# A two-layer graph network in float32 on one core: the bias of the neighbour product moves from a TensorE row to VectorE

### What does this kernel compute?

```python
h = jnp.maximum(_layernorm(x, axis=-1), 0.0)
x = x + _L0_gnn_ref(h, edge_weight, ..., src, dst)     # filter network on edges, sum per node, two products
h = jnp.maximum(_layernorm(x, axis=-1), 0.0)
x = x + _L1_gnn_ref(h, edge_index, W_self, b_self, W_neigh, b_neigh)
```

```python
out = x @ W_self.T + b_self
neigh = x[col] @ W_neigh.T + b_neigh
agg = jax.ops.segment_sum(neigh, row, num_segments=n)
return out + agg / jnp.clip(count, 1.0, None)[:, None]
```

### Which lines change?

The neighbour product is called without a bias number, so its 128x512 bias row and its weight load are no longer issued. `hidden_out` is moved from ScalarE to VectorE, where it stands after `edge_hots` and ahead of `message`, and it becomes an addition of the PSUM bank and the broadcast `bneigh` instead of a copy. It waits for the same two semaphores, and signals the same one.

```diff
+                    def hidden_out(j, par):
+                        dve.wait_ge(n_neigh, j + 1)
+                        if not at_first(j, 2):
+                            dve.wait_ge(h1_stored[par], half_count(j, par, 16) - 16)
+                        nc.vector.tensor_tensor(h1s[:, par, :, :], neigh_ps[:].rearrange("p (t c) -> p t c", t=QT),
+                                                bneigh[:].unsqueeze(1).broadcast_to([P, QT, C]), ALU.add).then_inc(n_hn, 1)
...
                         if there(s - 17):
                             edge_hots(s - 17, odd)
+                        if there(s - 12):
+                            hidden_out(s - 12, even)
                         if there(s - 3):
                             message(s - 3, odd)
...
-                    def hidden_out(j, par):
-                        act.wait_ge(n_neigh, j + 1)
-                        if not at_first(j, 2):
-                            act.wait_ge(h1_stored[par], half_count(j, par, 16) - 16)
-                        nc.scalar.activation(flat(h1s, par), neigh_ps[:], ACT.Copy).then_inc(n_hn, 1)
...
                         if there(s - 18):
                             rows_out(s - 18, even)
-                        if there(s - 12):
-                            hidden_out(s - 12, even)
                         if there(s - 11):
                             evacuate(s - 11, nhT[:], turn_ps[:], n_turned, n_neigh, n_hT, ACT.Relu)
...
-                            product(s - 11, neigh_ps, nhT, wneigh, 3, n_hT, n_hn, n_neigh)
+                            product(s - 11, neigh_ps, nhT, wneigh, None, n_hT, n_hn, n_neigh)
```

### What did one profiled run look like?

How to read it: one execution, slowest core, us unless ns; L and a number is a source line. 1 busy time by engine, 2 the same in 40 slices (tenths; PEclk the granted TensorE clock), 3 DMA queues, 4 the chain that set the end, 5 groups by cost and what they waited for, 6 DMA issues and landing times. The chain is left out here.

```text
span 1882.0 us, 49986 instructions
## 1 busy us (share of the span) xinstructions
PE 1690.9 (90%) x13254; PEld 1271.4 (68%) x13254; DVE 1418.4 (75%) x4622; ACT 1133.3 (60%) x2713; POOL 1119.4 (59%) x938
## 2 busy tenths in 40 slices
PE   2659679999999999999999999999999738888997
PEld 1223256777777777777777777777777628888897
DVE  8989647877787778777877777777777517777886
ACT  1007678877777777777777777777774303333333
POOL 5980144366666666666666666666653545566675
PEclk8769769999999999999999999999999859999999
DMA  2000035667777777777777766666666538999886
GB/s 81 0 0 1 23 94 141 177 202 209 217 211 206 207 212 215 207 206 213 212 204 206 208 196 185 187 193 190 184 177 184 144 107 254 265 272 269 244 224 171
DMA packets 293579, 333.96 MB, mean 177 GB/s; under 512 B 42220, under 2 KB 233710, under 8 KB 293486
## 3 DMA queue, kind: packets, MB, share of 16 engines
q1 hardware_dynamic: 216654, 255.35, 47.1%
q0 software_dynamic: 25088, 51.83, 10.0%
q10 hardware_dynamic: 51744, 25.70, 4.6%
HBM read 212.96 MB, written 119.75 MB: 177 GB/s over the span
## 5 line engine op out<-in xcount | busy, mean ns | idle before, releaser
L787 POOL DMA_INDIRECT xg<-in_x,srcs x392 | 418.6, 1068 | 423.4 <-issue 348.5
L798 POOL DMA_INDIRECT row_table<-row_out,posq x392 | 384.4, 981 | 174.3 <-issue 113.2
L1262 PE MATMUL psum<-bin_rows,bin_hot 128*128 128x129 f32 x2352 | 288.9, 281 | 53.7 <-DVE bin_hot L1235 53.5
L1262 PEld LDWEIGHTS psum<-bin_rows,bin_hot 128*128 128x128 f32 x2352 | 273.0, 193 | 69.7 <-DVE bin_hot L1235 40.3
L1235 DVE TENSOR_TENSOR bin_hot<-iota,bin_rel 128x1536 f32<-128x1536 f32 x98 | 176.6, 1802 | 5.3
L1125 PE MATMUL psum<-hwin,hotT 64*128 64x128 f32 x2352 | 166.5, 291 | 14.3 <-DMA hwin<-h_table 11.2
L870 DVE TENSOR_TENSOR msgw<-psum,efb 128x512 f32<-128x512 f32 x98 | 67.7, 691 | 147.2 <-PE psum L1091 117.9
L1125 PEld LDWEIGHTS psum<-hwin,hotT 64*128 64x128 f32 x2352 | 147.2, 197 | 26.9 <-issue 9.4
L1113 PE MATMUL psum<-hot,win 64*128 64x128 f32 x2352 | 159.3, 282 | 2.4 <-DVE hot L882 2.4
L1021 ACT ACTIVATE xn<-xg,shift,rstd 128x128 f32<-128x128 f32 x392 | 161.0, 494 | 0.0
L1089 PE MATMUL psum<-bias,ones 3*128 3x512 bf16 x392 | 152.1, 388 | 7.9 <-ACT h1s L1033 6.4
(11 more groups left out here) (174 smaller groups left out, 3870.8 us busy)
## 6 DMA issues: line engine op xcount, KB each, us to landing
bin_rows<-row_table SPq DMA_DIRECT2D x196, 195.0 KB, 3.2
win<-msg_table SPq DMA_DIRECT2D x392, 96.8 KB
hwin<-h_table SPq DMA_DIRECT2D x392, 96.0 KB
msg_table<-msgw SPq DMA_DIRECT2D x98, 258.0 KB
nx<-in_x_nodes SPq DMA_DIRECT2D x98, 256.0 KB
h_table<-h1s SPq DMA_DIRECT2D x98, 256.0 KB
y_table<-ys SPq DMA_DIRECT2D x61, 256.0 KB
out<-xg ACTq DMA_DIRECT2D x50, 256.0 KB, 3.8
```

Of the source, the lines that this page charges most:

```text
L787: nc.gpsimd.indirect_dma_start(out=xg[:, par, t, :], out_offset=None, in_=ins["x"], in_offset=bass.IndirectOffsetOnAxis(ap=srcs[:, par, t: ...
L798: nc.gpsimd.indirect_dma_start(out=row_dram, out_offset=bass.IndirectOffsetOnAxis(ap=posq[:, par, t:t + 1], axis=0), in_=row_out[:, par, t ...
L1262: last = nc.tensor.matmul(bank[2 * slot + b][:, h * MW:(h + 1) * MW], bin_hot[:, slot % 2, b, w, h * P:(h + 1) * P], bin_rows[:, slot, b, ...
```

### What were the times without the change?

| what | value |
|---|---|
| runs | 1879.74, 1882.81, 1878.91 us |
| profiled execution | 1883.8 us |
| its span | 1882.0 us |
| TensorE busy | 1690.9 us (90%) |
| VectorE busy | 1418.4 us (75%) |
| ScalarE busy | 1133.3 us (60%) |
| GpSimd busy | 1119.4 us (59%) |
| DMA | 333.96 MB, mean 177 GB/s |

### What was expected?

TensorE, busy throughout at full clock, was taken as the bound; 95 x 0.31 = 29.5 us off the profiled 1883.8 gives 1854.3 us (1850.2 against the median), other parts costing nothing; range 1843 to 1866.

### What happened to the run time?

Faster: a run takes 1.5% less time than it did.

The changed kernel took 1851.69 us (median of 4 runs, 1849.3 to 1854.16); the kernel before took 1879.33 us (4 runs). The ratio is 0.9851, with an interval of 0.9833 to 0.9869. That is 27.6 us less, where 29.5 us were forecast.

What follows compares the result with a forecast made beforehand.

Steps and rivals of the forecast that it cites:

- Part 1: TensorE's queue: without its bias row the neighbour product directly follows the filter product, saving 0.31 us per product.
- Rival A: TensorE: the bias row is worth less, 0.21 us per product, 20 us in all, ending at 1859.7 us; chance 0.10.
- 95 quads: Of 98 neighbour products, quads 95 to 97 lie beside DMA time; the rest save 95 x 0.31 = 29.5 us.
- Part 2: VectorE's added instruction per quad takes 0.69 us, hidden in the existing wait ahead of `message`, so it costs nothing.
- Rival C: VectorE's queue sets the step, so the added instruction is paid in full: 65.6 us slower, 1945.3 us; chance 0.06.
- the 0.77 us ahead of `node_out`: VectorE's idle time that would take up a `message` 0.69 us late before PE noticed.
- The wait for the store: VectorE's added wait for the `h1s` store two quads back: 2.7 us of room, costed at nothing, at most 4.8.
- 0.20 us of room: In a late step, the margin between VectorE's new instruction (ends 1438.34) and `nhT` (1438.54), which gates the self product.
- rival D: VectorE's wait for stores at the stage's end holds up the edge rows: 4.8 us at most, 1855.0; chance 0.04.
- 0.48 us left: SyncE's own step is at most 11.78 us, leaving this margin in a 12.26 us step; SyncE is next after PE.

Runs made afterwards that it cites:

- the second experiment: The changed kernel with the neighbour product's bias row put back on TensorE, so only the move to VectorE remains: 1881.43 us, ratio 0.9992.
- The last experiment: The changed kernel with the filter's bias also moved to VectorE (24 memsets ahead) and filter product L1105 put ahead of L1151 on TensorE: 1813.98 us, ratio 0.9643.

### Why was the prediction right?

- **What bounds the kernel.** TensorE. The row alone brought the whole gain, a row more cost 0.22 us in each step, and VectorE's addition a second time cost nothing in the steps of 12.26 us once its loop lay off the stalls.
- **Part 1, 0.31 us per product.** The step went from 12.57 to 12.26. Each of the distances came as put: 1.05 us from the filter product to the neighbour product (1.06 forecast), 1.00 to the transposes (0.99 forecast). Rival A, at 0.21 us, was wrong for this row, and right for a row that has its like beside it. Going by the distances at this very place was what kept the two apart.
- **95 quads.** That the sum, 29.5 us, agrees with the 29.69 us of the stage is in part luck. The quads up to 86 gave 0.317 each, the eight behind them 0.38, and the last three lost 0.61. The reason given for the late steps (an earlier chain through `nhT`) was too simple. In them L1151 stands directly ahead of the neighbour product, both with 128 rows, and without the bias row the distances from L1151 to the transposes fell by 0.52 us (2.37 to 1.85), the same 0.52 as for the filter's row. So 0.31 was the price at one place and not the price of the row. Part of the 0.52 was lost again in waits, and the step of quad 94 took 10.58 us in place of 9.71: from 1447 to 1453 us the granted clock was 0.50, the lower of the two levels (1.2 and 2.4 GHz), after PE had stood idle 0.73 us or more in each of six steps. In the kernel before it was 1.00 until 1480 us.
- **Part 2, hidden on VectorE.** It cost 0.69 us as priced. The gaps ahead of `message` that were to be left, 0.56 and 0.38 us, measured 0.64 and 0.48. Busy time per step is 0.8594 x 12.26 = 10.54 us, against 10.52 forecast. Rival C fell with the second experiment: the move alone left the step at 12.57 us. One reading was loose: the 0.77 us ahead of `node_out` has "issue" in its row and not PE. From 500 to 1300 us the kernel before has 37.1 us of such waits put to PE and 12.1 to "issue", so most of them are for PE.
- **The wait for the store.** In the middle of the stage it never bites. It was to be seen only at the very end, but it comes up in four late steps too. In one of them, the rows of the changed kernel on VectorE and PE:

```profile
1406.10 0.95 DVE L917 TENSOR_TENSOR hotT<-dst_keys,reach 128x768 f32<-128x768 int32 x1
1407.29 0.69 DVE L910 TENSOR_TENSOR h1s<-psum,bneigh 128x512 f32<-128x512 f32 x1 [0.24 <-DMA h_table<-h1s]
```

```profile
1405.55 1.05 PE L1092 MATMUL psum<-wneigh,nhT 128*128 128x128 f32 x8
1406.44 0.60 PE L1098 MATMUL psum<-ident,comb 128*128 128x128 f32 x4
1408.03 0.39 PE L1090 MATMUL psum<-bias,ones 3*128 3x512 bf16 x1 [0.99 <-DVE h1s L910]
```

  The self product starts at 1408.03, while ScalarE's `nhT` was done at 1407.68: 0.35 us behind it, where it is 0.10 in the steps without the wait. At 1398.70, 1435.58 and 1461.60 it starts 0.79, 0.40 and 0.77 us behind `nhT`. Over the four steps that is 1.9 us lost. The prediction had 0.20 us of room there and no term for it: it put the wait for the store at nothing, and saw it hold up only the edge rows at the end (rival D). The stage gained its 29.69 us with these waits in it, so they don't explain the 1.9 us that the median is short of the forecast (27.6 against 29.5); those are within the spread of the runs.
- **SyncE.** It had 0.48 us left by the prediction, and 0.44 us of wait per step are left after the change. The last experiment used them up, and the mean step (quads 25 to 75) stopped at 11.74, near the 11.78 that the prediction had set as SyncE's own.
- **What the prediction didn't see.** A kernel that is on TensorE in every step can still lose 60 us through where VectorE's loop lies in its program. Nothing in it looked at the length of the loops or at queue 14. The change adds nine instructions to the body (269 to 278) and happened to come out free of stalls; twenty instructions further on, the forecast would have had the wrong sign.

### What carries over to other kernels?

Where TensorE is full from start to start, take the price of a matmul from the distances at its own place, with its neighbours' heights in view: a bias row was worth 0.22 us per bank behind its like, 0.31 between a 50-row and a 128-row matmul and 0.52 between two 128-row ones, and an elementwise engine that already reads the bank, or has a gap of 0.7 us beside it, adds the bias for nothing or almost nothing. Then ask which queue is next (here SyncE, 0.44 us further on), as that decides what a second such change is worth. After any edit to a long loop, compare the instruction queue's packets with those of before: a jump there with "issue" waits at the loop's head points to the place of the code, and not to its work.

### What did the hardware show unexpectedly?

- Stalls at a loop's return on VectorE: 3.9 to 4.8 us with, mostly, 1.4 to 2.0 more within the step (addition twice), or 3.3 to 5.1 and then 1.5 to 2.8 (the change shifted by 20). Each comes with five packets of the instruction queue, and a shift of 20 to 40 instructions makes all twelve appear or go: about 60 us in all.
- Matmuls of unlike height side by side seem to cost TensorE about 0.2 us in this stream of float32 products, 0.1 on either side, at a granted clock of 1.00. Changing the order of two groups of matmuls was worth 25.8 us, almost as much as the change studied.
- The same 3-row, 512-column bias matmul costs 0.31 us between a 50-row and a 128-row matmul, 0.52 us between two of 128 rows and 0.22 us beside its like, while the profile gives it 0.37 to 0.39 us.
